# The index rows of the adjacency's one-hot comparisons are read from a PSUM bank instead of SBUF

## What was changed

Bank 4 of PSUM is unused in this stage. The kernel now views its first 285 columns as two float32 rows, copies the int16 rows into them once, ahead of the loop, and both comparisons read their first operand there. The second operand and the output stay in SBUF.

```diff
+    lo_iota, cell_iota = T.ps[:EC, 4, 0:P], T.ps[:EC, 4, P:P + WC]
...
-                    dve.tensor_tensor(T.sources[:, b], T.lo_iota[:].unsqueeze(1).to_broadcast([EC, CJ, P]),
+                    dve.tensor_tensor(T.sources[:, b], lo_iota.unsqueeze(1).to_broadcast([EC, CJ, P]),
                                       column(T.lo_col, g, P), ALU.is_equal).then_inc(S.sources_ready, 1)
...
-                    dve.tensor_tensor(T.cells[:, b], T.cell_iota[:].unsqueeze(1).to_broadcast([EC, CJ, WC]),
+                    dve.tensor_tensor(T.cells[:, b], cell_iota.unsqueeze(1).to_broadcast([EC, CJ, WC]),
                                       column(T.cell_col, g, WC), ALU.is_equal).then_inc(S.cells_ready, 1)
...
+            dve.tensor_copy(lo_iota, T.lo_iota[:]).then_inc(S.iotas_copied, 1)
+            dve.tensor_copy(cell_iota, T.cell_iota[:]).then_inc(S.iotas_copied, 1)
+            dve.wait_ge(S.iotas_copied, 2)
             dve.sem_inc(S.ct_added, 2)
             visits(dve, "dve", body, next_pass, last_counts)
```

More of the change, by code:

```diff
@@ L1617, in semaphores_by_name @@
     S.at_added, S.ct_added, S.pass_step = semaphores("at_added ct_added pass_step")
+    [S.iotas_copied] = semaphores("iotas_copied")
     S.counts_done, S.weighted_ready, S.sources_ready = semaphores("counts_done weighted_ready sources_ready")
```

## The program it belongs to

```python
Z = jnp.matmul(X, W)
msg = Z[edge_src] * edge_vals[:, None]
agg = jax.ops.segment_sum(msg, edge_dst, num_segments=X.shape[0])      # first convolution, weighted
...
agg = jax.ops.segment_sum(x[src], dst, num_segments=N)                 # second convolution, counts
deg = jax.ops.segment_sum(jnp.ones_like(dst, jnp.float32), dst, num_segments=N)
```

## The kernel as it stood

| what | value |
|---|---|
| median of 3 executions | 1735.75 us (1734.81 to 1742.01) |
| span of the profiled execution | 1734.7 us |
| first and last start of the sources comparison (line 400), 110 of them | 119.7 and 290.2 us |
| DVE (VectorE) busy, whole span | 855.8 us, 49% |
| PE (TensorE) busy, whole span | 1520.1 us, 88% |
| DVE busy from 150 to 200 us | 50.00 us of 50 |
| PE busy from 300 to 350 us (after the adjacency) | 50.00 us of 50 |

### Its profile

The page is one execution under the profiler, slowest core; times in us unless marked ns, Lnnn a source line. Parts: engine busy times, 40 slices in busy tenths (PEclk is TensorE's granted clock), DMA queues, the critical chain, the costliest instruction groups (busy, mean ns, idle before and its releaser), DMA issues. The chain is left out here.

```text
span 1734.7 us, 23836 instructions
## 1 busy us (share of the span) xinstructions
PE 1520.1 (88%) x7617; PEld 944.7 (54%) x7618; DVE 855.8 (49%) x1741; ACT 536.6 (31%) x1271; POOL 267.6 (15%) x355
## 2 busy tenths in 40 slices
PE   0478888989999999999998859999988999667987
PEld 0247776445545555555555556666663555465652
DVE  4629997555246666666665632222225001442331
ACT  0137775011225555555553211111116001121111
POOL 4004443000000000000000212222225000002215
PEclk9989999999999999999999959999999999857998
DMA  5000000002000000000003249999974000162336
GB/s 142 0 1 1 0 0 24 1 0 73 24 1 1 1 1 1 1 1 1 1 1 107 57 115 320 328 326 319 321 245 119 0 0 0 52 227 62 127 102 178
DMA packets 93977, 142.34 MB, mean 82 GB/s; under 512 B 13205, under 2 KB 50475, under 8 KB 93783
## 3 DMA queue, kind: packets, MB, share of 16 engines
q1 hardware_dynamic: 69655, 98.12, 18.5%
q0 software_dynamic: 14976, 26.81, 5.5%
q10 hardware_dynamic: 9280, 16.52, 2.8%
HBM read 115.09 MB, written 26.29 MB: 81 GB/s over the span
## 5 line engine op out<-in xcount | busy, mean ns | idle before, releaser
L737 PE MATMUL ps<-b_r 64*125 64x417 f32 x480 | 227.7, 560 | 1.6 <-PEq L650 0.9
L835 DVE COPY b_r<-ps 125x500 f32<-125x500 f32 (+1 forms) x240 | 138.0, 590 | 92.6 <-PE ps L753 92.6
L1062 PEld LDWEIGHTS ps<-b_r 128*128 128x128 f32 x1024 | 127.7, 196 | 34.4 <-issue 32.8
L815 DVE TENSOR_REDUCE b_row_max<-ps 125x1 f32<-125x1251 f32 x80 | 116.8, 1460 | 45.4 <-PE ps L737 45.4
L1062 PE MATMUL ps<-b_r 128*128 128x78 f32 x1024 | 125.6, 277 | 1.2 <-DVE b_r L1123 1.2
L1071 PE MATMUL ps<-b_r 128*78 128x512 f32 x256 | 122.0, 600 | 0.0
L445 ACT ACTIVATE b_r<-b_r 125x125 f32<-125x125 f32 x330 | 107.7, 389 | 45.4 <-DVE b_r L400 45.3
L473 PE MATMUL ps<-b_r 125*125 125x160 f32 x660 | 120.6, 320 | 0.0
L966 POOL TENSOR_TENSOR b_x<-b_x,b_r 125x512 f32<-125x512 f32 x10 | 12.7, 1267 | 678.2 <-DVE b_r L917 678.2
L753 PEld LDWEIGHTS ps<-b_ident,b_r 125*125 125x125 f32 x540 | 70.8, 187 | 85.1 <-issue 52.7
L806 ACT ACTIVATE b_r<-b_r,b_total 125x1250 f32<-125x1250 f32 x54 | 72.2, 1337 | 129.9 <-DVE b_total L825 129.9
(11 more groups left out here) (248 smaller groups left out, 2278.0 us busy)
## 6 DMA issues: line engine op xcount, KB each, us to landing
b_r<-L_ffn_w SPq DMA_DIRECT2D x128, 512.0 KB, 10.5
y<-b_r ACTq DMA_DIRECT2D x64, 156.0 KB
b_r<-L_ffn_W SPq DMA_DIRECT2D x2, 4096.0 KB, 20.0
y<-b_r ACTq DMA_DIRECT2D x24, 256.0 KB, 2.4
rows<-b_r SPq DMA_DIRECT2D x2, 2400.0 KB
b_x<-x SPq DMA_DIRECT2D x1, 2400.0 KB
out<-b_x SPq DMA_DIRECT2D x10, 240.0 KB
y<-b_r SPq DMA_DIRECT2D x1, 2048.0 KB, 11.3
```

The lines of the kernel that those rows point to most:

```text
L737: last = pe.matmul(T.ps[:P, 3 * (n % 2) + c, 0:CW], T.qt[b:b + DH, m, t * P:(t + 1) * P], T.kt[b:b + DH, m, starts[c]:starts[c] + CW], sta ...
L815: link(dve.tensor_reduce(T.row_max[:, n % 4:n % 4 + 1], T.ps[:P, s:s + 3, 0:CW], AX.XY, ALU.max))
L835: dve.tensor_copy(T.probs_t[:, n % 4, t0 * P:(t0 + k) * P], T.ps[:P, TURNED[g], 0:k * P])\
L1062: last = pe.matmul(T.ps[:, 2 + r % 2, f * CAP:(f + 1) * CAP], T.ew1[r % WS][:, k, f * 128:(f + 1) * 128], T.ex_t[:, r % 2, k, :], start=(k ...
```

## Expected

The prediction took VectorE to bound the adjacency stage. About 105 groups gaining 0.29 us each give 31 us, less about 0.5 us for the two copies: an estimate of 1705 us, range 1699 to 1716.

## Measured

The edit saved 1.5% of the run time.

The kernel with the change takes 1710.64 us (median of 4 executions, 1708.87 to 1715.53), beside 1737.8 us (median of 4 as well, one more than in the table above, 1734.81 to 1742.01) for the kernel before on the same chip. The ratio is 0.9848, with a 95% interval of 0.9825 to 0.9872: about 27 us less, 1.3% to 1.75%. The forecast was 1705 us, within 1699 to 1716.

The account below looks back on a forecast made before the run.

Parts of the forecast that it names:

- VectorE paces the loop, and the whole kernel waits for it: Adjacency stage: VectorE busy all 50 us of a steady stretch; the convolution needs all adjacency, so savings should reach the end.
- The two engines exclude each other: Sources comparison: VectorE and GpSimd exclude each other; with one SBUF operand, its 0.77 us term falls to 0.46.
- A group would cost 1.27 us: Adjacency loop: VectorE's 0.57 + 0.46 + 0.23 = 1.26 us a group, taken as 1.27; groups were 1.564 us apart.
- TensorE's 1.32 us of busy time a group: Adjacency loop: 0.844 x 1.564 us, including pipeline tails that close up; as a bound, the gain would be 26 us.
- About 105 groups gain 0.29 us, 31 us in all, and the first groups stay as they are: Adjacency loop of 110 groups: about 105 gain 0.29 us each, 31 us in all; the first few, slower, stay unchanged.
- The two copies cost 0.5 us: Copies of the rows into PSUM: about 0.5 us, taken off the 31 us gain.
- PSUM might be slower to read: Both comparisons: PSUM operand slows every element; if own time doubled, group 2.15 us, kernel about 1797; chance of slower 0.04.

## Looking back

### Why the prediction was right, and where a term was off

The main cause of the 27 us: in the adjacency loop, which VectorE paces, the sources comparison read two SBUF operands and had to wait in every group for GpSimd's addition, which itself had waited for the cells comparison. With one operand in PSUM it no longer waits. Its time fell from 0.844 to 0.538 us in the median, the group from 1.563 to 1.250 us, the loop from 170.5 to 141.9 us.

- **VectorE paces the loop, and the whole kernel waits for it.** Right. The loop took 28.6 us less, the first convolution behind it started 30.6 us earlier (1.7 of them gained ahead of the loop, by no effect of the change), and 27 us reached the end in the median.
- **The two engines exclude each other.** Right, and shown from both sides. With float32 rows in SBUF the kernel took 1737.5 us beside 1737.27, so the type is not the reason. With the rows in SBUF and GpSimd adding 10 elements instead of 160 it took 1714.9 us with the comparison at 0.538 us, so GpSimd is. With only the sources row in PSUM it took 1711.27 us, with only the cells row 1714.37 us in the median. In the traces of these two the sources comparison took 0.54 us: breaking either link of the chain was enough there, and the change does both. The Trainium skill, page "SBUF — State Buffer", section "Who interferes with whom", says that a VectorE instruction with two SBUF inputs contends with a GpSimd instruction that reads SBUF, and that the order of issue decides which of them blocks. The traces agree in both orders: with VectorE second its comparison took 0.84 us instead of 0.54, with GpSimd second its addition took 0.88 instead of 0.50.
- **A group would cost 1.27 us.** Nearly right: 1.25, the sum of VectorE's own terms. TensorE's 1.32 us of busy time a group was no bound, as forecast: it fell to 1.21 (48.25 us of 50, at 1.25 us a group).
- **About 105 groups gain 0.29 us, 31 us in all, and the first groups stay as they are.** This term was too large; the loop gained 28.6. The steady periods did gain 102 x 0.313 = 31.9 us. The start of the loop gained 1.5 more, which is luck: TensorE's clock rose about 4 us into the loop instead of 7. With 22 groups in the loop body instead of 10 and nothing else changed, the kernel before won 1.1 us there too. But a cost was missing: every ten groups VectorE's queue turns the loop, and branch and register load take 1.1 us in a row, 0.50 more than the instruction ahead of them covers. Ten turns cost 5.0 us. So the loop gave less than the 31 us, although its start and the groups' 1.25 instead of 1.27 us made up for a part. Before, the comparison waited for GpSimd anyway and the turn was hidden: with 22 groups in the loop body instead of 10, the changed kernel's loop took 3.0 us less, and the kernel before's gained nothing beyond its start.
- **The two copies cost 0.5 us.** They took about 0.5 us together (0.29 and 0.32, overlapping by 0.1), ahead of the loop. In the total they can't be seen: the loop began at 118.0 us with them and at 119.7 without.
- **PSUM might be slower to read.** It was not: the comparison with the row in PSUM took 0.538 us, and its shortest from SBUF 0.536.

Whether the cells row in PSUM alone always keeps the loop at 1.25 us a group stays open. Its executions ran from 1701.76 to 1727.69 us, and only one, of 1713.14, was profiled.

### What to carry to other kernels

When an engine's instruction is longer in a loop than the same instruction before its neighbour has started, look for what the neighbour does at that moment; an uncontended record in the same trace gives the price at once. Where a VectorE instruction with two SBUF operands runs beside a GpSimd instruction that reads SBUF, as here, try a constant operand in an unused PSUM bank; here it took the VectorE instruction out of the contention, and one instruction in the chain of waits was enough. After a wait is gone, the next thing to count is what it hid: here 5 us of loop turns in a queue that had been keeping up only because its engine was blocked.

### What the runs showed that was not expected

- A releaser named in the timeline can be wrong for a gap that the engine's own queue makes: ten gaps of 0.27 to 0.47 us were put down to ScalarE, and went away with the loop's turns.
- The kernel before had a faster rhythm for a moment. Its comparisons at 128.03, 129.37 and 130.71 us are 1.34 us apart and take 0.54 us each, before the loop settles at 1.56 us. The third of them and the one behind it, with GpSimd (timeline of the kernel before):

```profile
130.71 0.54 DVE L400 TENSOR_TENSOR b_r<-b_row_iota,b_r 125x375 f32<-125x375 int16 x1
130.74 0.87 POOL L428 TENSOR_TENSOR b_r<-b_r 125x160 f32 x1 [0.47 <-POOL b_r L428]
...
131.39 0.72 DVE L405 TENSOR_TENSOR b_r<-b_r 125x480 f32<-125x480 int16 x1
131.85 0.63 POOL L428 TENSOR_TENSOR b_r<-b_r 125x160 f32 x1 [0.24 <-POOL b_r L428]
132.04 0.85 DVE L400 TENSOR_TENSOR b_r<-b_row_iota,b_r 125x375 f32<-125x375 int16 x1
```

With GpSimd 0.03 us behind it the comparison takes 0.54 us, and GpSimd 0.87; with GpSimd 0.19 us ahead it takes 0.85. So the wait of 0.3 us a group depends on how the two engines' instructions fall, not on the operands alone.

- GpSimd's 0.50 us for 160 elements do not seem to exclude the other engine for all their length: with only the cells row in PSUM it ended 0.35 us after the comparison that it had waited for.
- The start of a record is not quite the moment that decides. With GpSimd adding 10 elements, one addition started at 199.99 us and the sources comparison at 200.01, and still the comparison took its own 0.53 us and the addition 0.64 instead of 0.22.
